# Cross-attention with a routed expert layer: unsplit float32 block products, a ring of twelve, grouped register loads, and a reordered start

## What was changed

Block products use the float32 block and the float32 weights directly, two matmuls of 256 columns in place of six; the low parts of the blocks and the splits of the weights go. The ring of blocks has twelve buffers and an output buffer of its own. SyncE and TensorE load rows and expert numbers four at a time. All the expert weights are loaded in the start phase. At the start the two masks come in one transfer, the load of Wv and of the later contexts waits for the first context, x from batch 2 on waits for Wv, an Exp on a small tile is placed ahead, and ScalarE copies the first transposed x before the mask work. The block table's computation is one instruction shorter and stands later in the last iteration, and in the second phase two block steps come between its two parts.

```diff
-    HR = 8
+    HR = 12
-        e_nat = sb("e_nat", [P, E, D])
-        eH = sb("eH", [P, KC, E, D], F32R)
-        eL = sb("eL", [P, KC, E, D], F32R)
+        ew = sb("ew", [P, KC, E, D])
-        ob = e_nat[:, 0:HR, :]
+        ob = sb("ob", [P, HR, D])
...
@@ sync
-            sp.dma_start(am8[:, :], attn_mask).then_inc(s("d_mk"), 16)
-            sp.dma_start(kp8[:, :], key_mask).then_inc(s("d_mk"), 16)
+            sp.dma_start(am8[:, :], masks_in).then_inc(s("d_mk"), 16)
...
+            sp.wait_ge(s("d_w2"), 16)
             for b in range(2, B):
                 load(b)
-            sp.dma_start(e_nat[:, :, :], expert_w.rearrange("e (k p) d -> k p e d", p=P)[0]).then_inc(s("d_e"), 16)
+            for k in range(KC):
+                sp.dma_start(ew[:, k, :, :], expert_w.rearrange("e (k p) d -> k p e d", p=P)[k]).then_inc(s("d_e"), 16)
...
             def load_block(j):
-                p = int(j >= NBP[0])
+                p, n = (1, j - NBP[0]) if j >= NBP[0] else (0, j)
+                if n % 4 == 0:
+                    some = range(n, min(n + 4, NBP[p]))
+                    _, values = nc.values_load_multi_w_load_instructions(
+                        ra[0:1, p, some.start:some.stop], (mybir.EngineType.SP,), min_val=0, max_val=E * CAPR - P)
+                    rows.update(zip(some, values))
                 if j >= HR:
                     sp.wait_ge(s(f"d_o{j % HR}"), 16 * (j // HR))
-                row = sp.value_load(ra[0:1, j:j + 1], min_val=0, max_val=E * CAPR - P)
-                sp.dma_start(hb[:, j % HR, :], rows_d[p][bass.ds(row, P), :]).then_inc(s(f"d_hb{j % HR}"), 16)
-
-            sp.wait_ge(s("g_e"), KC * EP)
+                sp.dma_start(hb[:, j % HR, :], rows_d[p][bass.ds(rows[n], P), :]).then_inc(s(f"d_hb{j % HR}"), 16)
...
@@ gpsimd
-            def split_experts(n):
-                ...
...
@@ tensor
                     for k in range(KC):
-                        pe.matmul(prod, bH[:, m % 3, k, :], eH[:, k, bass.ds(e, 1), :], start=False, stop=False)
-                        pe.matmul(prod, bH[:, m % 3, k, :], eL[:, k, bass.ds(e, 1), :], start=False, stop=False)
-                        t = pe.matmul(prod, bL[:, m % 3, k, :], eH[:, k, bass.ds(e, 1), :], start=False, stop=(k == KC - 1))
+                        t = pe.matmul(prod, bT[:, m % 3, k, :], ew[:, k, bass.ds(e, 1), :], start=False, stop=(k == KC - 1))
...
@@ scalar
+            act.wait_ge(s("c_warm"), 1)
+            act.activation(lc[:, 0, 0:1], warm[:, 0:1], ACT.Exp)
+            act.wait_ge(s("d_c0"), 16)
             act.dma_start(w_nat[:, 2, :, :], Wv).then_inc(s("d_w2"), 16)
...
             keys_high(0)
+            x_high(0)
             masks()
-            x_high(0)
...
@@ vector
-            def block_low(m):
-                ...
             def block_step(j):
-                if j < NB:
-                    block_low(j)
                 if j >= 2:
                     block_out(j - 2)
...
             slots(B - 1)
-            blocks(1)
-            for j in range(11, NB + 2):
+            block_rows(1)
+            block_step(11)
+            block_step(12)
+            block_experts(1)
+            for j in range(13, NB + 2):
                 block_step(j)
```

More of the change, by code:

```diff
@@ L18, with xattn_moe_kernel @@
 EPS = 1e-5
-def xattn_moe_kernel(nc, x, ctx_in, attn_mask, key_mask, Wq, Wk, Wv, Wo, bq_bk, bv, bo,
+def xattn_moe_kernel(nc, x, ctx_in, masks_in, Wq, Wk, Wv, Wo, bq_bk, bv, bo,
                      router_w, router_b, expert_w, expert_b, out):
     B, T, D = x.shape
-    S = key_mask.shape[0] - 8
+    S = ctx_in.shape[3]
     E = router_w.shape[1]
@@ L41, in xattn_moe_kernel @@
     NB = sum(NBP)
-    EP = E // 2
-    HR = 8
+    HR = 12
     CW = 2 * D + 2
@@ L80, in xattn_moe_kernel @@
         eb = sb("eb", [E, D])
-        am8 = sb("am8", [P, T], U8)
-        kp8 = sb("kp8", [P, B], U8)
+        am8 = sb("am8", [P, T + B], U8)
         amf = sb("amf", [P, T], BF16)
@@ L131, in xattn_moe_kernel @@
         trin = sb("trin", [P, E, E])
-        sbk = sb("sbk", [P, E])
         endb = sb("endb", [P, E])
@@ L140, in xattn_moe_kernel @@
         bef = sb("bef", [P, NBP[0]])
-        be = sb("be", [P, NB], I32)
-        ra = sb("ra", [P, NB], I32)
+        be = sb("be", [P, 2, 20], I32)
+        ra = sb("ra", [P, 2, 20], I32)
         hb = sb("hb", [P, HR, CW])
-        ob = e_nat[:, 0:HR, :]
+        ob = sb("ob", [P, HR, D])
         ebs = sb("ebs", [E, 2, D], F32R)
@@ L148, in xattn_moe_kernel @@
         warm = sb("warm", [P, 512], BF16)
-        bH = sb("bH", [P, 3, KC, P], F32R)
-        bL = sb("bL", [P, 3, KC, P], F32R)
+        bT = sb("bT", [P, 3, KC, P])
         lg = sb("lg", [P, TH, E])
@@ L179, in s @@
             return S_[name]
-        for n in ("d_w0 d_w1 d_w2 d_w3 d_e d_bqk d_mk d_bias d_z0 d_z1 d_c0 d_c1 d_sc0 d_sc1 d_ebs d_ebp "
-                  "c_pool c_late c_warm c_dve a_T g_eH g_e a_mk a_kbH a_kbL "
+        for n in ("d_w0 d_w1 d_w2 d_w3 d_e d_bqk d_mk d_bv d_bias d_z0 d_z1 d_c0 d_c1 d_sc0 d_sc1 d_ebs d_ebp "
+                  "c_pool c_late c_warm c_dve a_T a_mk a_kbH a_kbL "
                   "g_r1 g_r2 p_xT p_q p_k p_v p_st p_pv p_mx p_T p_ot p_on p_op p_hT p_lg "
@@ L185, in xattn_moe_kernel @@
                   "v_ve1 v_xn v_qL v_kL v_va v_mx v_on v_x1 v_ve2 v_nb v_lc v_oh "
-                  "a_ov g_bo p_rk v_slot v_be a_eb v_eb p_bT a_bH v_bL p_by v_by "
+                  "a_ov g_bo p_rk v_slot v_be a_eb v_eb p_bT a_bT p_by v_by "
                   "dve").split() + [f"d_x{b}" for b in range(B)] + [f"d_hb{i}" for i in range(HR)] + [f"d_o{i}" for i in range(HR)]:
@@ L225, in _ @@
             sp.dma_start(bqk[:, :, :], bq_bk).then_inc(s("d_bqk"), 16)
-            sp.dma_start(am8[:, :], attn_mask).then_inc(s("d_mk"), 16)
-            sp.dma_start(kp8[:, :], key_mask).then_inc(s("d_mk"), 16)
+            sp.dma_start(am8[:, :], masks_in).then_inc(s("d_mk"), 16)
             load(1)
-            sp.dma_start(bv_b[:, :], bv.partition_broadcast(P)).then_inc(s("d_bias"), 16)
-            sp.dma_start(bo_b[:, :], bo.partition_broadcast(P)).then_inc(s("d_bias"), 16)
+            sp.dma_start(bv_b[:, :], bv.partition_broadcast(P)).then_inc(s("d_bv"), 16)
             sp.dma_start(rb_b[:, :], router_b.partition_broadcast(P)).then_inc(s("d_bias"), 16)
@@ L233, in _ @@
             sp.dma_start(r_nat[:, :, :], router_w.rearrange("(k p) e -> p k e", p=P)).then_inc(s("d_bias"), 16)
+            for n in range(3):
+                sp.dma_start(bo_b[32 * n:32 * n + 1, :], bo.rearrange("(o d) -> o d", o=1)).then_inc(s("d_bias"), 16)
+            sp.wait_ge(s("d_w2"), 16)
             for b in range(2, B):
                 load(b)
-            sp.dma_start(e_nat[:, :, :], expert_w.rearrange("e (k p) d -> k p e d", p=P)[0]).then_inc(s("d_e"), 16)
+            for k in range(KC):
+                sp.dma_start(ew[:, k, :, :], expert_w.rearrange("e (k p) d -> k p e d", p=P)[k]).then_inc(s("d_e"), 16)
             sp.wait_ge(s("c_dve"), 2)
@@ L240, in _ @@
             sp.dma_start(rows_d[0].rearrange("(e r) d -> r e d", e=E)[0:P], zeros).then_inc(s("d_z0"), 16)
-            sp.wait_ge(s("g_e"), EP)
-            sp.dma_start(e_nat[:, :, :], expert_w.rearrange("e (k p) d -> k p e d", p=P)[1]).then_inc(s("d_e"), 16)
             sp.wait_ge(s("a_eb"), 1)
@@ L251, in _ @@
             sp.dma_start(rows_d[1].rearrange("(e r) d -> r e d", e=E)[0:P], zeros).then_inc(s("d_z1"), 16)
+            rows = {}
             def load_block(j):
-                p = int(j >= NBP[0])
+                p, n = (1, j - NBP[0]) if j >= NBP[0] else (0, j)
[4 more added lines that the diff above has]
+                    rows.update(zip(some, values))
                 if j >= HR:
                     sp.wait_ge(s(f"d_o{j % HR}"), 16 * (j // HR))
-                row = sp.value_load(ra[0:1, j:j + 1], min_val=0, max_val=E * CAPR - P)
-                sp.dma_start(hb[:, j % HR, :], rows_d[p][bass.ds(row, P), :]).then_inc(s(f"d_hb{j % HR}"), 16)
-            sp.wait_ge(s("g_e"), KC * EP)
+                sp.dma_start(hb[:, j % HR, :], rows_d[p][bass.ds(rows[n], P), :]).then_inc(s(f"d_hb{j % HR}"), 16)
             for p in range(2):
@@ L317, in late_constants @@
                                    base=0, pattern=[[1, P]], channel_multiplier=-1).then_inc(n, 1)
-                pool.affine_select(out=tri8[:, :, :], in_=tri8[:, :, :], compare_op=ALU.is_gt, fill=0.0,
+                pool.affine_select(out=tri8[:, :, :], in_=tri8[:, :, :], compare_op=ALU.is_ge, fill=0.0,
                                    base=0, pattern=[[1, E], [-1, E]], channel_multiplier=0).then_inc(n, 1)
@@ L328, in output_bias @@
                 n = s("g_bo")
-                pool.wait_ge(s("d_bias"), 16 * 5)
+                pool.wait_ge(s("d_bias"), 16 * 6)
                 pool.memset(bo3[:, :], 0.0).then_inc(n, 1)
@@ L387, in _ @@
                     output_bias()
-                for n in {-1: [0, 1], 0: [2, 3], 1: [4], 2: [5], 3: [6], 4: [7]}.get(i, []):
```

(82 more changed lines are left out.)

## The computation

```python
# x: (8, 256, 256), ctx: (8, 120, 256), 16 heads of 16, 8 experts, all float32
def _layernorm(x): return (x - mean(x)) / sqrt(var(x) + 1e-5)

q = (layernorm(x) @ Wq.T + bq);  k = ctx @ Wk.T + bk;  v = ctx @ Wv.T + bv   # split into 16 heads
scores = einsum('bqhd,bkhd->bhqk', q, k) / sqrt(16)       # masked by two masks
x = x + einsum('bhqk,bkhd->bqhd', softmax(scores), v) @ Wo.T + bo

hs = layernorm(x)
probs = softmax(hs @ router_w + router_b)
idx = argmax(probs);  gate = probs[idx]
x = x + gate * (hs @ expert_w[idx] + expert_b[idx])       # one expert for each token
```

## The kernel as it stood

| | |
|---|---|
| median of 3 runs | 243.35 us (238.5 to 244.87) |
| the profiled execution | 241.04 us, span 239.3 us |
| TensorE busy | 201.9 us (84%) |
| VectorE busy | 151.4 us (63%), of it low parts of blocks 12.6 us in 30 |
| ScalarE busy | 110.5 us (46%) |
| GpSimd busy | 84.1 us (35%) |
| mean granted TensorE clock | 0.94 |
| TensorE busy from 50 to 100 us | 49.62 us |
| TensorE busy from 175 to 225 us, in steps of 10 | 7.40, 8.52, 5.99, 7.47, 7.62 us |
| granted clock in the same steps | 0.91, 0.75, 0.93, 0.90, 1.00 |

### Its profile

One profiled execution on the slowest core, in us unless ns is written; L12 is line 12 of the kernel. 1 busy time (PEld: TensorE's weight loads), 2 busy tenths in 40 slices (PEclk: granted clock), 3 DMA queues, 4 the chain that ended last, 5 costly groups with the idle time before them and its releaser, 6 DMA issues.

```text
span 239.3 us, 5247 instructions
## 1 busy us (share of the span) xinstructions
PE 201.9 (84%) x1712; PEld 143.7 (60%) x1712; DVE 151.4 (63%) x503; ACT 110.5 (46%) x242; POOL 84.1 (35%) x119
## 2 busy tenths in 40 slices
PE   6599895999999999999999998598795955957760
PEld 2366562666686676676675565375594944956650
DVE  4429778588669769769757749713656674455540
ACT  0554764665775775775765561641424111112110
POOL 6170696030140440440400401300445655646452
PEclk9979999999999999999999999956998699799995
DMA  7899101490000110110110100265224556466710
GB/s 213 301 346 376 37 3 34 150 343 13 3 0 0 48 47 0 54 38 0 47 45 3 62 29 0 91 183 171 91 67 120 193 145 201 139 203 190 207 44 0
DMA packets 15446, 25.34 MB, mean 106 GB/s; under 512 B 2843, under 2 KB 7351, under 8 KB 15418
## 3 DMA queue, kind: packets, MB, share of 16 engines
q1 hardware_dynamic: 11980, 16.78, 23.3%
q0 software_dynamic: 2720, 6.32, 7.1%
q10 hardware_dynamic: 720, 1.91, 2.4%
HBM read 14.46 MB, written 12.37 MB: 112 GB/s over the span
## 4 chain that ended last, share of the span: by engine, by line
PE 53%; DVE 21%; issue 9%; DMA 6%; SPq 5%; ACT 2%; POOL 2%; POOLq 0%; DVEq 0%; ACTq 0%
PE ps L432 13%; DVE nm L1044 6%; PE ps L542 6%; PE ps L502 5%; PE ps L513 5%; PE ps L498 5%; PE ps L472 4%; PE ps L426 4%; DMA kp<-in_key_mask_dram 3%; PE ps L476 3%; SPq L258 2%; SPq L257 2%; PE ps L589 2%; DVE st L923 2%; DMA out_dram<-e_nat,hb 1%
## 5 line engine op out<-in xcount | busy, mean ns | idle before, releaser
L733 ACT ACTIVATE pr<-ps 120x512 f32<-120x512 f32 x64 | 33.0, 603 | 19.3 <-PE ps L502 19.3
L1044 DVE TENSOR_REDUCE nm<-ps 128x4 bf16<-128x480 f32 x64 | 37.5, 649 | 5.0 <-PE ps L476 5.0
L363 POOL DMA_INDIRECT out_dram<-e_nat,hb x30 | 29.5, 983 | 28.3 <-DVE e_nat L1084 20.5
L726 ACT ACTIVATE bH<-ps 128x256 fp32r<-128x256 f32 x30 | 11.2, 382 | 46.6 <-PE ps L589 37.7
L349 POOL TENSOR_TENSOR rs<-ve,mhalf 128x2 f32<-128x2 f32 x8 | 5.7, 713 | 71.4 <-DVE ve L928 71.4
L1084 DVE SCALAR_TENSOR_TENSOR e_nat<-ps,hb 128x256 f32<-128x256 f32 x30 | 14.4, 480 | 12.5 <-PE ps L607 7.4
L589 PE MATMUL ps<-identf,hb 128*128 128x128 f32 x60 | 13.6, 312 | 8.9 <-issue 3.6
L325 POOL TENSOR_TENSOR rs<-ve,mhalf 128x2 f32<-128x2 f32 x8 | 5.6, 704 | 41.6 <-DVE ve L928 41.5
L432 PE MATMUL ps<-xT,w_nat 128*128 128x256 f32 x64 | 17.2, 415 | 3.1 <-ACT xT L756 3.1
L1077 DVE TENSOR_TENSOR bL<-ps,bH 128x256 fp32r<-128x256 f32 x30 | 12.6, 422 | 11.1 <-ACT bH L726 6.4
L358 POOL DMA_INDIRECT rows_by_expert<-xr,slot x16 | 16.2, 1014 | 7.5 <-DVE slot L1013 4.1
(11 more groups left out here) (146 smaller groups left out, 445.6 us busy)
## 6 DMA issues: line engine op xcount, KB each, us to landing
hb<-rows_by_expert SPq DMA_DIRECT2D x30, 257.0 KB
rows_by_expert<-zer SPq DMA_DIRECT2D x2, 2056.0 KB, 10.6
xr<-in_x_dram SPq DMA_DIRECT2D x8, 256.0 KB, 7.9
e_nat<-in_expert_w_dram SPq DMA_DIRECT2D x2, 1024.0 KB, 7.3
ctxs<-in_ctx_dram ACTq DMA_DIRECT2D x1, 840.0 KB, 7.1
out_dram<-e_nat,hb POOLq DMA_INDIRECT x30
w_nat<-in_Wk_dram ACTq DMA_DIRECT2D x1, 256.0 KB, 3.5
w_nat<-in_Wq_dram ACTq DMA_DIRECT2D x1, 256.0 KB, 4.4
```

What stands on the lines that cost most here:

```text
L363: pool.indirect_dma_start(out_rows, bass.IndirectOffsetOnAxis(ap=hb[:, j % HR, C_ID:C_ID + 1].bitcast(U32), axis=0), ob[:, j % HR, :], Non ...
L733: act.activation(pr[:, r, :, :], SC[r][0:S, :], ACT.Exp, scale=SCALE).then_inc(s("a_exp"), 1)
L1044: v.tensor_reduce(nm[:, b % 2, h, :, 2 * r:2 * r + 2], SC[r][:, 0:G * S].rearrange("p (c e s) -> p c e s", c=KC, e=2), AX_X, ALU.max, nega ...
```

## A guess before measuring

Chains through several engines were taken to bound the start and roughly the last 70 us, a nearly full TensorE the middle. Start 1, products 9, ring and loads 2: 12 us off 243.35, so 231.5 us, between 225 and 238.5.

## Timing with the edit

Faster: a run takes 6.2% less time than it did.

The changed kernel takes 225.13 us (median of 10, 223.33 to 227.35) against 240.99 us for the kernel before in the same rounds (238.5 to 244.87). The ratio is 0.938, 95% interval 0.934 to 0.943: 6.2% less. The profiled execution took 224.54 us, span 222.6 us.

A forecast was written before the change was run, and what follows sets the result against it.

The forecast's parts named there:

- cheaper block products: Tail, TensorE: full float32 block products replace the six split matmuls, 12 us over 30 blocks, about 9 on the path.
- a block takes 0.4 us less: Tail, TensorE: a block with product, bias and transposes falls from 1.92 to 1.52 us.
- about 9 us on the path: Tail: of 12 us saved over 30 blocks, about 9 count, as the last two batches' routing runs between the first eleven.
- Ring and grouped loads: Tail, SyncE: a ring of twelve and grouped register loads take its waits for stores off the chain, 2 us.
- Start: Start, ScalarE: copying transposed x before the mask work, with one mask load, frees up to 1.2 us, taken as 1.
- GpSimd as the next limit: Tail: GpSimd's stores need 1.4 us a block, just under TensorE's new 1.52, capping the gain without removing it.
- The way to a slower kernel: Tail: TensorE's clock halves for 13 blocks, 1.52 us more each, about 251 us; slower by over 2% given 0.03.

## Looking back

### Why the prediction was right on the sum and wrong on its terms

The forecast was 12 us off the median known then, 243.35 us: 231.5 us, 4.9% less, with 225 to 238.5 as the range. Measured were 225.13 us, just inside, and 6.2% less than the kernel before, whose larger set of executions had a median of 240.99 us. The direction was right and the size near, but not for the reason given: three quarters of the forecast gain were to come from cheaper block products, which brought about 3 us. That the sum came near is luck.

- **Main cause of the measured outcome.** No single part carries it; several small ones add up. Each alone, against the kernel before: the block table moved behind the normalisation 0.980 (0.972 to 0.988), the start 0.988 (0.982 to 0.993), the float32 products 0.989 (0.982 to 0.996). Their product, 0.957, is what the changed kernel measured with a ring of eight and single loads (0.956). The changed kernel itself has 0.938 (0.934 to 0.943), and in a second set 0.954 (0.944 to 0.964), so the ring and the loads add anything from under 1 us to 4 us. The largest part that was run alone is the table's place, about 4.7 us (3 to 7 by its interval).
- **The step that was left out: the table's place.** The forecast gave the reordering in the last iteration no price. In the kernel before, VectorE computed the block table (3.4 us) ahead of a normalisation that TensorE waited 2.1 us for. The gap itself costs 1.5 to 1.7 us in every trace: 7.2 to 7.3 us from the first to the second half of the last batch's scores with the table ahead, and 5.6 us with it behind. In the profiled execution of the kernel before, the granted clock also fell after the gap, to 0.59 and 0.50, that is to TensorE's lower level, 1.2 GHz, for most of 10 us, and the way from these scores to the first block output took 25.1 us. In two other traces with the same gap, the one with only the products changed and the one with only the start changed, the clock stayed at 1.00 there, and it took 20.4 and 20.9 us. Put back in the changed kernel, the old order gave 225.4 us in one execution and 234.32 in another, at mean granted clocks of 0.977 and 0.931, a median of 229.6 us, while the changed kernel beside it stayed within 226.11 to 227.02. So 1.5 to 1.7 us of the gain are accounted for. That the rest is a rarer fall of the clock fits these numbers but is not shown: the longest executions were not traced, and with the table moved the clock fell all the same, to 0.66 to 0.77 between 170 and 200 us.
- **The step that failed: "a block takes 0.4 us less" on TensorE, "about 9 us on the path".** The split matmuls were read as 0.21 us each from rows at 189 us, where the granted clock was 0.50 (0.75 over the 10 us around). The float32 matmul was read, at 0.88 us for four instructions, from a row at full clock. At full clock both are: 0.12 us for a split matmul, 0.71 us for six, and 0.86 us for the float32 product. So a block costs TensorE 0.15 us more after the change, not 0.4 less. The Trainium skill, page "FP8 and Floating Point Precision", section "TensorE Precision Notes", says that true FP32 takes four passes through the array. This case's traces come near: 0.43 us for a float32 matmul against 0.12 us for a split one of the same 256 columns, 3.6 times as much.
- **What the products did bring.** Alone they took 3.2 us off the median (234.49 against 237.73 us), and the stage of 30 blocks became 2.0 us shorter (59.0 to 57.0 us). As TensorE has no less to do at equal clock, what is left are VectorE's 12.6 us of low parts with the hand-over through them, GpSimd's 15 us of weight splits early on, and differences of the clock between executions; none of them was run by itself. In the changed kernel the six split-type matmuls and the VectorE step, put back without the low parts of the weights, gave 226.57 us against 225.13 (ratio 0.948 against 0.938, with overlapping intervals), and the block stage was not longer, at 53.5 us against 55.0.
- **Ring and grouped loads: 2 us forecast.** With both undone the kernel took 227.33 us against 225.13, but the ratios give 4 us and the second set of the changed kernel (226.43 us) under 1 us, so the size is neither confirmed nor refuted. With the ring of eight alone 227.75 against 226.43 beside it, with single loads alone 225.83; which of the two counts is open.
- **Start: 1 us forecast, about 3 us measured (1.2% of 240).** Only the mask work ahead of the copy of x, 1.2 us, was counted. Also ahead of it were a table load of 1.28 us in ScalarE's first activation and 1.28 us of waiting for the second mask's transfer. With the new start alone the copy started 3.2 us earlier, and the eight query matmuls ran in 1.99 us in place of 3.48, at a granted clock of 1.00 in place of 0.63 and 0.52. The Trainium skill, page "ScalarE: Activation LUTs", section "What ACT_TABLE_LOAD costs", gives about 1283 ns for the load itself, and the trace's 1.28 us agrees; the small Exp placed ahead moves it to 1.7 us, where ScalarE has nothing else to do.
- **GpSimd as the next limit.** It holds at the end, at 1.28 us for a store (0.98 and 0.30) and not 1.4: the last five stores of the kernel with split-type products stood back to back. It does not hold for the whole stage, as 8 of the 30 stores of the changed kernel waited for VectorE's output, 9.7 us in all. This is read from traces; no run took GpSimd's work away.
- **The way to a slower kernel**, a clock that falls to half for the last 13 blocks under lighter TensorE work, did not come. In the trace of the changed kernel it was 0.52 from 185 to 190 us and 1.00 in the 25 us after; the mean over the span was 0.964 to 0.987.

### What to carry to other kernels

Before two instructions are compared by rows, look at the granted clock of the stretch that each row comes from: a factor of two between the two levels turned 0.15 us more into 0.4 us less. In a diff with one loud change and several quiet moves, price each move: which engine waits for the instruction that changed its place. Before two traces are compared at a late point, compare them at an early one too: an offset of 1.5 us from the start hid the whole cost of a gap here. And a gap on TensorE can cost more than its length in an execution where the clock falls after it: here 4 to 5 us more, in one trace of the four that have this gap.

### What was not expected of the hardware

- The same gap of about 2 us on TensorE was followed by half clock in one trace (0.59 and 0.50 in the 10 us after it, in the kernel before) and by a clock of 1.00 in three others (only the products changed, only the start changed, the table put back). One kernel with the gap spread from 225.4 to 234.32 us over five executions, at mean clocks from 0.977 to 0.931.
- Full float32 matmuls cost TensorE more than three split-type matmuls in their place: 0.43 us against 3 x 0.12 = 0.36 us for 256 columns at full clock.
- VectorE and GpSimd each lost 15 us of busy time, and the products' part of the gain, which nearly all of both belongs to, was about 3 us.
